# Graph layers with one-hot aggregation: the sums' products stream one window of 42 columns instead of three

### Which function is being tuned?

```python
# layer 0: normalised convolution; layer 1: attention-like messages
msgs = norm[:, None] * h[src]
out = segment_sum(msgs, dst)                       # first aggregation
x = layernorm(x + out + bias)
...
w_ij = mlp(edge_attr_64) + mlp(edge_attr_32)       # silu(x @ w0 + b0) @ w1 + b1, hidden 256
alpha = (q[dst] * w_ij * k[src]).sum(-1) / sqrt(16) * edge_weight[:, None]
out = segment_sum(alpha[..., None] * v[src], dst) / 16   # second aggregation
x = layernorm(x + out)
```

### What does the change do?

The helper that streamed three tiles' columns goes; both sums stream the 42 columns of their own tile. The two windows of bank 7 move to its start. The products, their order, their weights (the gathered rows or messages) and all waits stay. First and last product of a pair start and stop the accumulation as before.

```diff
-        sum1_ps = bank[7][:, 2 * WIN:3 * WIN]
-        span_ps = bank[7][:, 5 * WIN:5 * WIN + WIDE]
+        sum1_ps = bank[7][:, 0:WIN]
+        span_ps = bank[7][:, WIN:WIN + WIDE]
         q_ps = bank[5:7]
-        sum2_ps = bank[7][:, 2 * WIN:3 * WIN]
+        sum2_ps = bank[7][:, 0:WIN]
...
-            def add_tile(rows, b, k):
-
-                first = k if k + 2 < 2 * TILES else k - 2
-                at = 2 * WIN - (k - first) * WIN
-                return pe.matmul(bank[7][:, at:at + 3 * WIN], rows,
-                                 onehot[:, b, first:first + 3, :].rearrange("p t n -> p (t n)"), start=(k == 0),
-                                 stop=(k == 2 * TILES - 1), skip_group_check=True)
-
             def sum1(s):
...
                     for t in range(TILES):
-                        mm = add_tile(gath1[:, k, t * D:(t + 1) * D], b, j * TILES + t)
+                        mm = pe.matmul(sum1_ps, gath1[:, k, t * D:(t + 1) * D],
+                                       onehot[:, b, j * TILES + t, :], start=(j == 0 and t == 0),
+                                       stop=(j == 1 and t == TILES - 1), skip_group_check=True)
                 mm.then_inc(s_sum1, 1)
...
                 for t in range(TILES):
-                    mm = add_tile(msg[:, j, t, :], pair.slot(2), j * TILES + t)
+                    mm = pe.matmul(sum2_ps, msg[:, j, t, :], onehot[:, pair.slot(2), j * TILES + t, :],
+                                   start=(j == 0 and t == 0), stop=(j == 1 and t == TILES - 1),
+                                   skip_group_check=True)
                 mm.then_inc(s_sum2, 1)
```

### What does the profiler show before the change?

One profiled execution on the slowest core, in us unless ns is written; L12 is line 12 of the kernel. 1 busy time (PEld: TensorE's weight loads), 2 busy tenths in 40 slices (PEclk: granted clock), 3 DMA queues, 4 the chain that ended last, 5 costly groups with the idle time before them and its releaser, 6 DMA issues.

```text
span 1835.1 us, 45034 instructions
## 1 busy us (share of the span) xinstructions
PE 1597.1 (87%) x12982; PEld 1484.3 (81%) x12982; DVE 1343.6 (73%) x3260; ACT 921.8 (50%) x1393; POOL 1344.6 (73%) x1260
## 2 busy tenths in 40 slices
PE   3359999999898977999999999899989898989995
PEld 3258888888888867888889888898889898988884
DVE  8886676677777466777777777777767776877776
ACT  0054545555555374555555555555555554555553
POOL 6767777777777607777777777777777777777772
PEclk9999999999999988999999999999999999999997
DMA  2033333333333265666665666555656555565653
GB/s 96 13 107 102 103 98 99 102 108 103 104 104 103 75 166 156 169 172 179 170 174 168 173 168 177 163 167 165 173 168 172 168 167 167 165 173 169 175 168 104
DMA packets 177666, 259.29 MB, mean 141 GB/s; under 512 B 80699, under 2 KB 91765, under 8 KB 177444
## 3 DMA queue, kind: packets, MB, share of 16 engines
q0 software_dynamic: 51840, 132.72, 25.4%
q1 hardware_dynamic: 120016, 120.99, 23.2%
q10 hardware_dynamic: 5716, 4.55, 0.8%
HBM read 235.32 MB, written 22.79 MB: 141 GB/s over the span
## 4 chain that ended last, share of the span: by engine, by line
POOL 53%; issue 21%; PE 9%; DVE 7%; DMA 6%; SPq 1%; POOLq 1%; DVEq 1%; ACT 1%; ACTq 0%
POOL arena L699 51%; PE bank L980 3%; PE bank L990 2%; PE bank L1023 2%; DMA late<-in_dst_row 1%; POOL tile_f L634 1%; DMA arena<-kv_d,idx 1%; DVE arena L1215 1%; DMA arena<-xs_d,idx 1%; DMA xraw<-in_sph_t 1%; DVE count L1364 1%; POOLq L716 1%; PE bank L962 1%; DVE key_hot L1352 0%; DVE stats L1428 0%
## 5 line engine op out<-in xcount | busy, mean ns | idle before, releaser
L699 POOL DMA_INDIRECT arena<-kv_d,idx x808 | 868.7, 1075 | 264.5 <-issue 261.7
L980 PEld LDWEIGHTS bank<-w,hid 128*128 128x128 f32 x6464 | 803.8, 198 | 21.4
L980 PE MATMUL bank<-w,hid 128*128 128x128 f32 x6464 | 812.1, 282 | 0.0
L803 ACT ACTIVATE hid<-bank,b 128x512 f32<-128x512 f32 x808 | 495.5, 683 | 326.4 <-PE bank L964 311.1
L699 POOL DMA_INDIRECT arena<-xs_d,idx x408 | 407.1, 998 | 134.4 <-issue 131.0
L962 PE MATMUL bank<-xsplit,w_hi 128*128 128x512 f32 x808 | 348.6, 442 | 107.3 <-ACT hid L803 79.5
L795 ACT ACTIVATE xsplit<-xraw 64x1024 fp32r<-64x1024 f32 x202 | 212.3, 1052 | 268.1 <-DMA xraw<-in_sph_t 241.9
L962 PEld LDWEIGHTS bank<-xsplit,w_hi 128*128 128x128 f32 x808 | 156.7, 194 | 141.6 <-ACT hid L803 88.1
L1332 DVE TENSOR_TENSOR xsplit<-xraw,xsplit 64x1024 fp32r<-64x1024 f32 x202 | 246.5, 1221 | 7.1 <-ACT xsplit L795 0.8
L1364 DVE TENSOR_TENSOR count<-count,bank 128x200 f32 x400 | 144.6, 361 | 128.6 <-issue 57.0
L990 PE MATMUL bank<-onehot,late 128*128 128x126 f32 x1616 | 215.2, 282 | 5.3 <-DVE late L1540 2.5
(11 more groups left out here) (147 smaller groups left out, 1316.2 us busy)
## 6 DMA issues: line engine op xcount, KB each, us to landing
late<-relrow_d SPq DMA_DIRECT2D x103, 256.0 KB
xraw<-in_rad_t SPq DMA_DIRECT2D x205, 128.0 KB
xraw<-in_sph_t SPq DMA_DIRECT2D x410, 64.0 KB
w_sb<-w_d SPq DMA_DIRECT2D x52, 256.0 KB, 3.7
w_d<-w_sb SPq DMA_DIRECT2D x51, 256.0 KB
arena<-kv_d,idx POOLq DMA_INDIRECT x808
arena<-xs_d,idx POOLq DMA_INDIRECT x408
qwin<-q_d SPq DMA_DIRECT2D x101, 31.5 KB
```

Of the source, the lines that this page charges most:

```text
L699: pool.indirect_dma_start(gath[:, k, t * width:(t + 1) * width], None, table, bass.IndirectOffsetOnAxis(ap=idx[:, pair.slot(4), j * TILES ...
L803: act.activation(hid[:, s.slot(2), c, :], hid_ps[s.sub(4, c, 4 * s.total).slot(len(hid_ps))][:, :], ACT.Silu, bias=b0[:, c:c + 1]).then_in ...
L980: mm = pe.matmul(w_ps[:, t * D:(t + 1) * D], hid[:, b, c, t * P:(t + 1) * P], w1[:, c, :], start=False, stop=(c == 3), skip_group_check=True)
```

### How long did it take before?

| | |
|---|---|
| time, median of 3 runs | 1834.49 us (1833.81 to 1839.17) |
| the profiled execution's own time | 1836.9 us |
| its span | 1835.1 us, 45034 instructions |
| TensorE matmul (PE) busy | 1597.1 us (87%), 12982 instructions |
| TensorE weight load (PEld) busy | 1484.3 us (81%) |
| VectorE (DVE) busy | 1343.6 us (73%) |
| ScalarE (ACT) busy | 921.8 us (50%) |
| GpSimd (POOL) busy | 1344.6 us (73%) |
| mean granted TensorE clock | 0.963 |

### Did it help?

Change in run time: +0.44%.

The changed kernel takes 1842.78 us (median of 9 runs, 1840.99 to 1847.21) against 1834.98 us (median of 10) for the kernel before on the same chip. The ratio is 1.0044, interval 1.0033 to 1.0056: slower by 7.8 us. The time lies inside the stated range, but on the side that was not forecast.

A forecast was written before the change was run, and what follows sets the result against it. The prediction took GpSimd's back-to-back gathers to bound the kernel. Part of 6.2 us idle time plus a shorter drain gave 1 to 4 us, nothing was added: 1834.5 less 2.5, 1832 us, range 1820 to 1846 us.

The forecast's parts named there:

- the side that was not forecast: Whole kernel: slower than before, given chance 0.20; the forecast was 1832 us, 2.5 us less than 1834.5 us.
- GpSimd sets the pace: Both sweeps: gathers issued back to back, with their idle time, fill 1674.7 of 1835.1 us; faster TensorE mostly waits longer.
- The saving on TensorE: Matmuls of both sums, 215.2 and 107.4 us busy: a third of the columns streamed, 100 to 215 us less work.
- nothing is added: same instructions, same waits, same gathers: Whole kernel: the change adds no time, so only the gain of 2.5 us counts against 1834.5 us.
- gathers may get shorter: GpSimd's gathers: shorter if VectorE's work falls elsewhere, could give 10 us; faster by over 0.3% had chance 0.23.
- The rival named in the prediction, a lower granted clock: Sweeps: more idle lowers TensorE's clock, its work outlasts GpSimd's pace, about 1870 us; slower had chance 0.20.
- The drain: Behind the last gather: a shorter end, together with part of 6.2 us idle before gathers some 1 to 4 us.

### Why was the prediction wrong?

**That GpSimd sets the pace was right, and the runs showed it.** The prediction said that the gathers, issued back to back, bound both sweeps, and that less TensorE work would turn into waiting. With products of 168 columns the sums' matmuls were busy 72.5 us longer, TensorE as a whole 39.9 us (1597.1 to 1637.0, at a higher granted clock), and the kernel took the same time (ratio 0.9992, 0.9972 to 1.0012). With the low part of the features' split made by ScalarE as a mere scaled copy, and VectorE's subtraction left out, the gathers were busy 88.1 us less and the kernel took 84.4 us less (1751.94 against 1836.33 us).

**The saving on TensorE was mis-sized.** The estimate was 100 to 215 us. The matmuls' busy time fell by 20.3 us (215.2 to 203.7 and 107.4 to 98.6 us), that of TensorE as a whole rose by 9.5 us (1597.1 to 1606.6, at a granted clock of 0.952 instead of 0.963), and from the start of a block of eight matmuls to the start of the next work it was 0.86 us instead of 0.87: 108 to 109 ns for each instruction with either width. With 168 columns it was 1.09 us, 136 ns each. Each f32 product loads 128 weight columns of its own, and the profile has a weight load of 193 ns beside every matmul of 282 ns; up to 126 columns the streaming hid behind something that doesn't shrink with it, most likely that load. The rows before the change held the hint: matmuls of 126 and of 128 columns had one mean, 282 ns, as had the weight loads, 193 and 198 ns, and nothing in them showed that the mean went with the columns. As TensorE was off the path this error didn't move the forecast, but it made a change of timing look like a removal of work.

**The step that failed is "nothing is added: same instructions, same waits, same gathers".** The prediction took the length of a gather as fixed from the slower side; it allowed that gathers may get shorter, and had no term for longer ones. A gather takes 0.95 us if it starts free. If it starts while VectorE runs an operation with two SBUF inputs, and not in its last 0.13 us, it ends 0.82 us after that operation. What a gather takes beyond 0.947 us is its held time. In sweep 2 of the kernel before it came to 103.8 us over the 808 gathers. In the changed kernel it was 109.0 us, and the gathers of sweep 2 took 1119.9 us from first start to last end instead of 1114.7. Since GpSimd sets the pace, this passes into the time one to one.

**The main cause of the measured 7.8 us is this longer held time of sweep 2's gathers.** With narrow products in sweep 2 alone the kernel lost 0.32% (interval 0.11 to 0.54%), about 5.9 us, with the clock hardly changed (0.961 against 0.963), and that profile has 1120.8 us for the gathers and 110.6 us of held time. With narrow products in sweep 1 alone it lost 0.07% (-0.09 to 0.23%), and sweep 2 took 1115.9 us. The two kernels' means are 5.3 us apart (1.9 to 8.6 us). With the subtraction off VectorE in both kernels, narrow products still lengthened sweep 2 from 1041.3 to 1049.1 us, again all in held time. Three profiles with 126 or 168 columns in sweep 2 have 1114.4 to 1115.9 us; five with 84 or 42 columns, two of them with a filler product, have 1119.7 to 1121.8 us. These are single profiles, and one kernel's times spread over more than 5 us, so their sizes are worth less than their order.

**Why narrow products make VectorE's operations hold the gathers longer is argued, not shown.** The added holds are those of the message product and of the product with the stored weights (+4.5 and +3.6 us), less 2.8 us at the split. The first two together are 39.6 to 40.7 us in the three profiles with 126 or 168 columns in sweep 2, 41.8 us with 84 and 47.0 to 47.7 us in the four with 42. In the changed kernel no more gathers start during the stored-weights product than before (39 and 40), but it has 0.07 us more left to run when one does (median 0.37 against 0.30 us). By about as much is a sum there earlier (1.04 instead of 1.11 us after its block's start), and two VectorE operations wait for a sum: the addition of a pair's window and the next message product. The next work on TensorE starts as before. That the shift of the one against the other makes the longer holds fits the fillers too: a filler product of 128 or 8 columns ahead of each four put back the sum's end and TensorE's next work alike, so that the distance between the two stayed that of the narrow products (0.17 us; it is 0.21 with 84 columns and 0.24 with 126), and left sweep 2 at 1120.2 and 1121.8 us. With 168 columns the distance is 0.28 us, but the time left is that of 126 columns. No run moved the sum's end alone. And 84 columns cost nothing in the median (ratio 0.9998, 0.9975 to 1.0022), so the loss is not in proportion to the columns left out.

**The rival named in the prediction, a lower granted clock, came true in sweep 1 and only there.** From 120 to 660 us the clock fell from 0.98 to 0.95, and TensorE was busy 504.2 us instead of 495.8 for about the same instructions. The share of its 512-column matmuls at 1.2 GHz was 20% instead of 9%, 17% with narrow products in sweep 1 alone, 7% with wide products there and narrow ones in sweep 2, and 3% with 168 columns. In sweep 2 it was 1 to 2% throughout. TensorE has slack in sweep 1, so the cost appears only where that slack ends: the last count product took 9.24 us instead of 6.39, and from the last gather of sweep 1 to the first of sweep 2 it was 56.5 us instead of 51.6. Of these 4.9 us, 3.0 are that the product ends later behind the last gather, and 2.0 lie in the matmuls behind it, at a granted clock of 0.82 instead of 0.86. In the profiles this is as large as the loss of sweep 2. Against it stand 4.4 us by which sweep 1's gathers were shorter, but another profile with 126 columns in sweep 1 has them as short, so that is variation. In the time the part of sweep 1 is smaller: narrow products in sweep 1 alone had 56.7 us of handover, yet the kernel took only 2.1 us more in the median, within its interval. How much of the 7.8 us is the handover stays open; up to 4 us lie within that interval. The 1870 us that the prediction gave this rival assumed that the clock would fall in both sweeps.

The Trainium skill, "TensorE: Matmul & The Clock Gate", section "What's actually happening", says that the throttled clock is the default and that activity releases it. The trace of sweep 1 doesn't contradict it: with less to stream the share of 512-column matmuls at half clock rose from 9% to 20%. Which activity counts, no run here shows.

**The drain was forecast to shorten by some microseconds.** It went from 33.8 to 33.4 us.

### What carries over to other kernels?

Before counting on fewer streamed columns, compare the start of a block with the start of the next work at two widths in the trace: 42 and 126 columns both took about 108 ns an instruction here, and only 168 took longer (136 ns). Where GpSimd issues indirect gathers back to back, its pace isn't fixed: look at how its instructions' lengths spread (0.95 us free, up to 1.98 us held), find the VectorE operations with two SBUF inputs behind the long ones, and move those first. Here the split's subtraction alone was worth 84 us, ten times what the columns cost. (The run that showed it has a scaled copy on ScalarE in its place; what a complete split off VectorE would gain, no run shows.) In a kernel paced in this way a change to any other engine can shift these meetings by some microseconds either way, so a forecast of "no change" needs a range for them on both sides.

### What was not expected of the hardware?

- A gather's instruction on GpSimd takes 0.94 to 0.95 us if it starts free, and ends 0.82 us after a VectorE operation with two SBUF inputs that was running at its start (276 of 808 gathers in sweep 2 are lengthened, up to 1.98 us). Operations with one input in PSUM did not hold it: 132 gathers that started under them took 0.94 to 0.96 us.
- Leaving out 84 of 126 streamed columns changed the pace of f32 products with weights of their own by 1 ns in 108; adding 42 raised it to 136 ns.
- The share of half-clock matmuls in sweep 1 doubled from 9% to 20% by streaming 42 columns instead of 126 in 816 of TensorE's instructions, while the count of instructions hardly changed.
